# GpSimd also adds the narrow diagonal steps, their sum is multiplied two steps into the next block, and swap, row copy, loads and normalisation change engine or place

## Chip, cores, metric

One core of a Trainium2 chip runs the whole program. The metric is device microseconds of one execution, lower is better.

## What is computed

A transformer block on x of 2048 x 512: causal block-masked attention with 16 heads of 32 channels, then a mixture of 32 experts. The change touches only the attention, up to the context:

```python
q, k, v = (x @ w.T for w in (w_q, w_k, w_v))        # x is layer-normed
q, k = _rope(q), _rope(k)                            # x * cos + rot * sin, rot = halves swapped
scores = einsum('bhqd,bhkd->bhqk', q, k) * SCALE     # masked above the diagonal
attn = softmax(scores); ctx = attn @ v               # then ctx @ w_o.T, layer norm, experts
```

## The kernel before

**Projection (`project`).** The 2048 tokens go in 4 chunks of 512. A chunk has 8 slots (q and k, 4 head groups each) of 12 matmuls into a PSUM bank `a_qk`, then the values `a_v`. ScalarE (ACT) copies a bank to `a_raw` (`copy_raw`, L350), SyncE (SP) moves its two halves of 64 partitions crosswise to `a_rot` by two DMAs (`swap_halves`, L204), GpSimd (POOL) makes `a_by_cos` (L277), VectorE (DVE) multiplies `a_rot` by sin (L422, waits for the two DMAs), adds (L427), and splits the result with ACT (L356, L432). SP stores it. In the middle of the stage, at slot 16, SP also issues eight loads for the attention in one go (`load_first`). DVE's stream also holds what TensorE (PE) needs of the next chunk: `a_x` (L401) and `turned_lo` (L408), which frees the bank of the transposes L287.

**Attention (`attention`).** 16 blocks: 4 head groups times 4 chunks of 512 queries. Block b has 4, 8, 12 or 16 steps of 128 keys (160 steps in all; blocks 0, 4, 8, 12 have 4, blocks 3, 7, 11, 15 have 16). The last three steps of a block meet the diagonal and have 384, 256 and 128 columns instead of 512. A step is 4 score matmuls (L683), 4 exponentials on ACT (L737) into one of 6 `probs` buffers, 4 matmuls with the values into `pv` (L694), and the denominators `den`, in one of two ways: by 4 more matmuls with a matrix of ones (L700), or, for the steps in the list `added`, by GpSimd, which adds `probs` to `sums` (L647), which PE multiplies by ones once at the end of the block (L706). Between the scores lie the 640 `max` units of later blocks (matmul L667, reduction on DVE L770). When a block's maxima are complete, DVE negates and splits them (L778 to L786), PE turns them (L674, `turn`), and the rows go into `q_stack` by four small DMAs (L623). The six `ring` banks are handed out in turn to scores, max units and turns, so that PE comes to a stop six banks after one that ACT or DVE has not read.

The list `order`, made by `attention_order` from planned costs, is the sequence of all these items; every engine runs its own items of it in this sequence, with semaphores between them. At the end of a block, `normalise` is: ACT copies `pv` (L745) and issues the loads of the next group (3 DMAs, and 12 more after blocks 3 and 7); DVE turns `den`, takes the reciprocal, turns it back and multiplies (L803, L805, L808, L814); SP stores.

Of the kernel before, what the change touches and what calls it, by code (L numbers as in the profile page):

```python
# [18 lines left out]
P = 128  # L19
# [104 lines left out]
def load_heads(eng, to, heads_dram, s, g, c, ready):  # L124

    for r, part in enumerate(((0, 0, 1), (0, 1, 0))[s]):
# [13 lines left out]
def project(nc, signals, x_dram, identity_dram, weights, cos_dram, sin_dram, score_rows, heads_dram, rows_dram,  # L140
# [8 lines left out]
    with ExitStack() as ctx:  # L149
# [22 lines left out]
        rot_in = [signals.sem(f"a_rot_in{r}") for r in range(RING)]  # L172
# [16 lines left out]
        def _(sp):  # L189
# [8 lines left out]
            def swap_halves(slot):  # L198
                r = slot % RING
                sp.wait_ge(raw_copied, slot + 1)  # L200
                if slot >= RING:
                    sp.wait_ge(sin_done, slot - RING + 1)
                for to in (0, HALF):
                    sp.dma_start(rot[to:to + HALF, r], raw[HALF - to:P - to, r]).then_inc(rot_in[r], 16)  # L204

# [14 lines left out]
            def load_first():  # L220
                for r in (0, NG % RING):
                    sp.wait_ge(heads_out[r], 32 * len(range(r, NG + 1, RING)))
                sp.wait_ge(rows_out, 16)
                cols = slice(0, QC)
                load_heads(sp, first_q, heads_dram, 0, 0, 0, first_in)
                load_heads(sp, first_k, heads_dram, 1, 0, 0, first_in)
                load_rows(sp, first_q, rows_dram, 0, 0, first_in)
                load_rows(sp, first_k, rows_dram, 1, 0, first_in)
# [12 lines left out]
            for slot in range(N + 2):  # L241
# [3 lines left out]
                if slot < N:  # L245
                    swap_halves(slot)
# [4 lines left out]
                if slot == N // 2:  # L251
                    load_first()
# [78 lines left out]
        def _(act):  # L331
# [13 lines left out]
            def copy_raw(slot):  # L345
                act.wait_ge(projected, slot + 1)
                if slot >= RING:
                    act.wait_ge(cos_done, slot - RING + 1)
                    act.wait_ge(rot_in[slot % RING], 2 * uses(slot))
# [32 lines left out]
        def _(dve):  # L382
# [34 lines left out]
            def rope(slot):  # L417
# [3 lines left out]
                dve.wait_ge(rot_in[r], 32 * (slot // RING + 1))  # L421
# [41 lines left out]
def attention_order(steps, units, first_step):  # L463
# [10 lines left out]
    waiting = []  # L474
# [9 lines left out]

    while n <= last_unit[0]:
# [6 lines left out]
    for s, (b, i, kt, q0) in enumerate(steps):  # L492
# [16 lines left out]
    order.append(("normalise", blocks - 1))  # L509
# [4 lines left out]
def attention(nc, signals, heads_dram, rows_dram, v, first_q, first_k, ctx_dram, ident):  # L514
# [15 lines left out]
    added = [[i for i in range(steps_in[b] - QT + 1) if i % QT != QT - 1] if qc else []  # L530
# [5 lines left out]
    bank_of, use_of, uses = {}, {}, {"exp": 0, "max": 0}  # L536
    taken_by = [None] * RING
    freed_before = {}
    for what, *at in order:
        if what in ("scores", "max", "turn"):  # L540
            key, by = (what, *at), "exp" if what == "scores" else "max"
# [6 lines left out]
    with ExitStack() as ctx:  # L548
# [23 lines left out]
        negmax_done, negmax_split = signals.sem("b_negmax_done"), signals.sem("b_negmax_split")  # L572
        max_rows_set, max_rows_in = signals.sem("b_max_rows_set"), signals.sem("b_max_rows_in")
# [40 lines left out]
        def _(sp):  # L614
# [3 lines left out]
            for c in range(NQ):  # L618
                load_rows(sp, kst[1][c], rows_dram, 1, c, k_in[1][c])
            for b, (g, qc) in enumerate(blocks):  # L620
                sp.wait_ge(max_rows_set, b + 1)
                for j in range(HG):
                    sp.dma_start(qst[qc][MAX_ROW:MAX_ROW + 2, j].bitcast(F32),  # L623
                                 max_rows[j * D:j * D + 2, :].bitcast(F32)).then_inc(max_rows_in, 16)
                if b >= 2:
                    store_ctx(sp, b - 2)
# [1321 lines left out]
```

## Time and profile before

| what | us |
|---|---|
| median of 3 runs | 1916.9 (1909.63 to 1918.97) |
| the profiled execution | 1918.82 |
| its span | 1917.0 |
| PE, DVE, ACT, POOL busy in it | 1600.5, 1136.6, 785.5, 901.4 |

Busy times are of the whole span; the stages have different limits, and what waits for what is read stage by stage. Times in the rows below count from the start of the span: projection until 181, attention until 823, then norms, routing, shared and routed experts.

### The profile page before, as it was taken

How to read it: one execution, taken by the hardware profiler on the slowest of the kernel's cores; microseconds unless marked ns; L12 is line 12 of the kernel's file. 1: busy time of each engine (PE TensorE's matmuls, PEld its weight loads, DVE VectorE, ACT ScalarE, POOL GpSimd, SP SyncE). 2: the span in 40 equal slices, each digit the busy share in tenths (PEclk: the TensorE clock that was granted, in tenths of full speed). 3: DMA queues.
4: the chain of work that ended last, by engine and by line, in shares of the span. 5: the costliest groups of instructions: out<-in, count | busy, mean ns of one | idle time of the engine just before them, and what ended most of it. 6: DMA issues, size and time to landing. Idle time of an engine off the chain costs nothing. (4 is left out here: it accounts for less than half of the span.)

```text
span 1917.0 us, 27193 instructions
## 1 busy us (share of the span) xinstructions
PE 1600.5 (83%) x9010; PEld 1176.0 (61%) x9010; DVE 1136.6 (59%) x2044; ACT 785.5 (41%) x1549; POOL 901.4 (47%) x620
## 2 busy tenths in 40 slices
PE   7987489979879899868659999999799999999400
PEld 5766244445445445325548888888699999999400
DVE  7766498667667777037565554555655454555366
ACT  3322145545446556714411222121466666666211
POOL 2322025826627647825423221110567676766475
PEclk9988699889889999977679999999999999999755
DMA  6766810040040100043111010120577767676365
GB/s 206 228 182 190 159 34 26 10 111 23 24 104 24 29 28 2 12 136 118 53 49 34 17 32 18 19 59 12 181 243 231 258 225 248 229 241 207 98 197 170
DMA packets 130830, 213.98 MB, mean 112 GB/s; under 512 B 14200, under 2 KB 66680, under 8 KB 130744
## 3 DMA queue, kind: packets, MB, share of 16 engines
q1 hardware_dynamic: 97925, 135.46, 23.4%
q10 hardware_dynamic: 20547, 44.03, 8.2%
q0 software_dynamic: 12288, 33.60, 5.5%
q8 instruction: 39, 0.64, 0.1%
q14 instruction: 31, 0.25, 0.0%
HBM read 157.93 MB, written 46.74 MB: 107 GB/s over the span
## 5 line engine op out<-in xcount | busy, mean ns | idle before, releaser
L770 DVE TENSOR_REDUCE tops<-ring 128x1 f32<-128x512 f32 (+3 forms) x640 | 348.2, 604 | 155.7 <-PE ring L667 153.3
L737 ACT ACTIVATE probs<-ring 128x512 f32<-128x512 f32 (+3 forms) x640 | 303.2, 536 | 320.8 <-PE ring L683 293.2
L647 POOL TENSOR_TENSOR sums<-sums,probs 128x2048 f32<-128x2048 f32 x60 | 274.5, 4575 | 31.5 <-ACT probs L737 25.5
L667 PE MATMUL ring<-k_stack,q_stack 112*128 112x512 f32 (+2 forms) x480 | 176.0, 388 | 12.2 <-DVE tops L770 8.8
L683 PE MATMUL ring<-q_stack,k_stack 114*128 114x512 f32 (+1 forms) x480 | 181.9, 399 | 3.8 <-DVE tops L770 3.6
L647 POOL TENSOR_TENSOR sums<-probs 128x2048 f32<-128x2048 f32 x12 | 54.9, 4575 | 273.4 <-ACT probs L737 273.4
L1292 POOL DMA_INDIRECT ids_scratch<-s_token,s_slot x64 | 65.6, 1025 | 211.0 <-DMA ids_scratch<-s_token,s_slot 204.5
L683 PEld LDWEIGHTS ring<-q_stack,k_stack 114*128 114x128 f32 x480 | 90.7, 194 | 113.6 <-ACT probs L737 46.0
L694 PE MATMUL pv<-probs,v 128*32 128x512 f32 (+3 forms) x1280 | 156.7, 562 | 2.8 <-ACT probs L737 2.8
L1546 PE MATMUL e_gu<-e_xgT,e_wg 128*128 128x256 f32 (+1 forms) x1152 | 152.1, 281 | 6.0 <-POOL e_wu L1511 6.0
L1546 PE MATMUL e_gu<-e_xgT,e_wu 128*128 128x256 f32 (+1 forms) x1152 | 150.8, 280 | 0.0
L1511 POOL TENSOR_TENSOR e_wu<-e_wu_raw,e_wu 128x704 fp32r<-128x704 f32 x64 | 107.8, 1707 | 90.3 <-ACT e_wu L1588 90.2
L1546 PEld LDWEIGHTS e_gu<-e_xgT,e_wg 128*128 128x128 f32 (+1 forms) x1152 | 144.5, 181 | 9.0 <-issue 6.3
L1557 PE MATMUL e_d<-e_wd,e_hid 128*128 128x512 f32 (+1 forms) x576 | 142.3, 400 | 2.5 <-DVE e_hid L1669 2.5
L1546 PEld LDWEIGHTS e_gu<-e_xgT,e_wu 128*128 128x128 f32 (+1 forms) x1152 | 141.3, 180 | 0.0
L1078 PE MATMUL s_g<-xfT,s_wg 128*128 128x512 f32 x528 | 134.0, 402 | 6.9 <-DVEq L1370 6.9
L1515 POOL TENSOR_TENSOR e_wd<-e_wd_raw,e_wd 128x512 fp32r<-128x512 f32 (+1 forms) x96 | 133.8, 1420 | 0.0
L1383 DVE TENSOR_TENSOR s_hid_full<-s_u,s_silu 128x512 f32<-128x512 f32 x44 | 30.4, 692 | 174.0 <-ACT s_silu L1351 174.0
L1078 PE MATMUL s_u<-xfT,s_wu 128*128 128x512 f32 x528 | 130.3, 394 | 0.0
L1351 ACT ACTIVATE s_silu<-s_g 128x512 f32<-128x512 f32 x44 | 26.4, 600 | 251.7 <-PE s_u L1078 251.7
L1324 PE MATMUL s_d<-s_wd,s_hid 128*128 128x512 f32 x528 | 127.8, 391 | 0.6 <-DVE s_hid L1387 0.6
L1656 DVE TENSOR_TENSOR e_wg<-e_wg_raw,e_wg 128x704 fp32r<-128x704 f32 x64 | 57.0, 932 | 119.1 <-ACT e_wg L1588 119.1
(187 smaller groups left out, 2851.5 us busy)
## 6 DMA issues: line engine op xcount, KB each, us to landing
e_wg_raw<-in_w_gate SPq DMA_DIRECT2D x32, 704.0 KB, 4.4
e_wu_raw<-in_w_up SPq DMA_DIRECT2D x32, 704.0 KB, 5.7
y_scratch<-e_y ACTq DMA_DIRECT2D x32, 512.0 KB, 6.4
e_wd_raw<-in_w_down SPq DMA_DIRECT2D x31, 512.0 KB, 4.6
k_stack<-k_scratch ACTq DMA_DIRECT2D x42, 256.0 KB
a_rot<-a_raw SPq DMA_DIRECT2D x64, 128.0 KB, 2.8
q_scratch<-a_hilo SPq DMA_DIRECT2D x32, 256.0 KB, 2.7
k_scratch<-a_hilo SPq DMA_DIRECT2D x32, 256.0 KB, 2.4
```

The source lines that it names most:

```text
L647: pool.tensor_tensor(sums[:], so_far, probs[s % PROBS][:], ALU.add).then_inc(summed, 1)
L667: pe.matmul(out[:, 0:w], qst[qc][0:M_ROWS, j, qt % QT * P:(qt % QT + 1) * P], kst[g % 2][kc][0:M_ROWS, j, 0:w], start=True, stop=True).the ...
L683: pe.matmul(out[:, q0:QC], kst[g % 2][kt // QT][0:S_ROWS, j, kt % QT * P:(kt % QT + 1) * P], qst[qc][0:S_ROWS, j, q0:QC], start=True, stop ...
L694: last = pe.matmul(pv[j * D:(j + 1) * D, q0:QC], v[:, kt, g * P + j * D:g * P + (j + 1) * D], probs[s % PROBS][:, j, q0:QC], start=(i == 0 ...
L737: act.activation(probs[s % PROBS][:, j, q0:QC], ring[bank_of["scores", s, j]][:, q0:QC], ACT.Exp, scale=scale).then_inc(exp_done, 1)
L770: dve.tensor_reduce(tops[:, blocks[b][0] % 2, qt, j, kc:kc + 1], ring[bank_of["max", n]][:, 0:w], AX.X, ALU.max).then_inc(max_done, 1)
L1078: last = pe.matmul(bank, w[:, of_w, k], xfT[:, of_x, k, chunk * QC:(chunk + 1) * QC], start=(k == 0 and part == 0), stop=(k == KC - 1 and ...
L1324: last = pe.matmul(dp[:, t], hid[:, c % 2, of_h, t * P:(t + 1) * P], wd[b][:, of_w], start=(part == 0), stop=(part == 2))
L1511: pool.tensor_tensor(lo, raw, hi, ALU.subtract).then_inc(up_split, 1)
L1515: pool.tensor_tensor(lo, raw, hi, ALU.subtract).then_inc(down_split, 1)
L1546: last = pe.matmul(gu[0:w, n, s], weights[b][:, of_w, k, f0:f0 + w], xgT[:, of_x, k], start=(k == 0 and part == 0), stop=(k == KC - 1 and ...
L1557: last = pe.matmul(dp[:, t], hid[0:w, of_h, n, t * P:(t + 1) * P], wd[b][0:w, of_w, n], start=(n == 0 and part == 0), stop=(n == NF - 1 an ...
```

## The change

In the projection the two swapping DMAs become two ACT copies of 64 partitions straight from PSUM, ahead of the copy to `a_raw`, and `load_first` issues one DMA per slot over 8 slots. In the attention: `added` takes in the three narrow steps too (108 additions instead of 72, the new ones over the step's own columns), so those steps lose their L700 matmuls; the L706 matmuls become an item `sums`, two steps into the next block where that one has GpSimd additions of its own, at once where it has none (after blocks 3, 7, 11, 15); DVE's normalisation becomes three items between the scores of the step after; the maxima are copied by ACT instead of DVE, after score 3 of the step instead of score 1, and ACT issues the four small DMAs; all the stack loads go to SP.

```diff
@@ project
+                for to in (0, HALF):
+                    act.copy(rot[to:to + HALF, slot % RING], qk[HALF - to:P - to, slot % BANKS])\
+                        .then_inc(halves_swapped, 1)
                 act.copy(raw[:, slot % RING], qk[:, slot % BANKS]).then_inc(raw_copied, 1)
...
-                dve.wait_ge(rot_in[r], 32 * (slot // RING + 1))
+                dve.wait_ge(halves_swapped, 2 * (slot + 1))
...
-                if slot == N // 2:
-                    load_first()
+                if 0 <= slot - N // 2 < 8:
+                    load_first(slot - N // 2)
@@ attention_order
+    sums_at = {first_step[b + 1] + (2 if (b + 1) % NQ else 0): b for b in range(blocks - 1)}
...
-            if j == 1:
+            if j == HG - 1:
                 order.extend(("turn", t) for t in turn_now)
+            if parts:
+                order.append(parts.pop(0))
...
-                order.append(("normalise", steps[s - 1][0]))
+                order.append(("weighed", steps[s - 1][0]))
+            if s in sums_at:
+                order.append(("sums", sums_at[s]))
+                parts = [("normalise", sums_at[s], part) for part in range(3)]
@@ attention
-    added = [[i for i in range(steps_in[b] - QT + 1) if i % QT != QT - 1] if qc else []
+    added = [[i for i in range(steps_in[b]) if i % QT != QT - 1 or i == steps_in[b] - 1] if qc else []
...
-                    pool.tensor_tensor(sums[:], so_far, probs[s % PROBS][:], ALU.add).then_inc(summed, 1)
+                    pool.tensor_tensor(sums[:, :, q0:QC], so_far[:, :, q0:QC], probs[s % PROBS][:, :, q0:QC], ALU.add)\
+                        .then_inc(summed, 1)
...
             for b, (g, qc) in enumerate(blocks):       # SP
+                sp.wait_ge(pv_done, first_step[b] + steps_in[b])
+                if g + 1 < NG:
+                    load_stack(sp, 0, g + 1, qc)
+                if g == 0:
+                    load_rows(sp, kst[1][qc], rows_dram, 1, qc, k_in[1][qc])
+                    load_stack(sp, 1, 1, qc)
+                if qc == NQ - 1 and g + 2 < NG:
+                    for c in range(NQ):
+                        load_stack(sp, 1, g + 2, c)
                 store_ctx(sp, b)
...
+            def max_to_rows(b):                        # ACT
+                g, qc = blocks[b]
+                act.wait_ge(turned, b + 1)
...
+                act.copy(max_rows[:], ring[bank_of["turn", b]][:]).then_inc(max_rows_set, 1)
+                act.wait_ge(max_rows_set, b + 1)
+                for j in range(HG):
+                    act.dma_start(qst[qc][MAX_ROW:MAX_ROW + 2, j].bitcast(F32),
+                                  max_rows[j * D:j * D + 2, :].bitcast(F32)).then_inc(max_rows_in, 16)
```

GpSimd's first addition of a block still waits for the L706 matmuls of the block before. PE no longer waits for `ones` before its first max unit.

ACT in the projection, slots 3 and 4, before (x4 is four instructions, a_qk the PSUM bank):

```order
L350 COPY a_raw<-a_qk 128x512
L343 CAST a_xh<-a_tp 128x4x128
L356 CAST a_hilo<-a_roped 128x512
L350 COPY a_raw<-a_qk 128x512
L343 CAST a_xh<-a_tp 128x4x128
```

and in the changed kernel:

```order
L343 COPY a_rot<-a_qk 64x512 x2
L345 COPY a_raw<-a_qk 128x512
L335 CAST a_xh<-a_tp 128x4x128
L351 CAST a_hilo<-a_roped 128x512
L343 COPY a_rot<-a_qk 64x512 x2
L345 COPY a_raw<-a_qk 128x512
L335 CAST a_xh<-a_tp 128x4x128
```

Two copies per slot have come in ahead of the copy to `a_raw`.

ACT at the end of block 3 (its narrow steps, then the first steps of block 4), before:

```order
L737 ACTIVATE probs<-ring 128x128 x4
L737 ACTIVATE probs<-ring 128x512 x4
L745 COPY pv_raw<-pv 128x512
L127 DMA q_stack<-q_scratch 32x4x512 x3
L127 DMA k_stack_first<-k_scratch 32x4x512 x3
L127 DMA k_stack_1<-k_scratch 32x4x512 x3
L127 DMA k_stack_2<-k_scratch 32x4x512 x3
L127 DMA k_stack_3<-k_scratch 32x4x512 x3
L737 ACTIVATE probs<-ring 128x384 x4
```

and, in the changed kernel, from the narrow steps of block 2 into block 3:

```order
L743 ACTIVATE probs<-ring 128x384 x4
L758 CAST max_rows<-ring 128x512
L761 DMA q_stack<-max_rows 2x512 x4
L743 ACTIVATE probs<-ring 128x256 x4
L743 ACTIVATE probs<-ring 128x128 x4
L743 ACTIVATE probs<-ring 128x512 x4
L751 COPY pv_raw<-pv 128x512
L743 ACTIVATE probs<-ring 128x512 x4
```

The 15 issues behind the copy of `pv` are gone from ACT (they are on SP), and one copy with four issues stands inside the narrow steps.

PE at the end of block 1 before (the last narrow step, then L706):

```order
L694 MATMUL pv<-probs,v 32x128 x4
L700 MATMUL den<-probs,ones_d 32x128 x4
L706 MATMUL den<-sums,ones_d 32x512 x4
L683 MATMUL ring<-q_stack,k_stack_first 128x512
L667 MATMUL ring<-k_stack_1,q_stack 128x512
```

and in the changed kernel, the same last step (first five rows), and then its sum two steps on:

```order
L702 MATMUL pv<-probs,v 32x128 x4
L691 MATMUL ring<-q_stack,k_stack_first 128x512
L675 MATMUL ring<-k_stack_1,q_stack 128x512
L691 MATMUL ring<-q_stack,k_stack_first 128x512
L675 MATMUL ring<-k_stack_2,q_stack 128x512
...
L675 MATMUL ring<-k_stack_first,q_stack 128x512 x2
L702 MATMUL pv<-probs,v 32x512 x4
L717 MATMUL den<-sums,ones_d 32x512 x4
```

The denominators of the narrow step are gone, and the sum stands behind the values of two steps of block 2.

## Rows read from the trace of the kernel before

**Rows 1.** Stages: start:end, length, busy PE, PEld, DVE, ACT, POOL; PEclk, DMA share, GB/s.
```profile
0.00:181.40 181.40, 149.87 (x640) 121.35 (x640) 120.30 (x189) 60.90 (x109) 58.48 (x52) 0.94 0.65 204
181.40:227.30 45.90, 14.58 (x45) 10.52 (x45) 20.11 (x47) 0.00 (x0) 0.12 (x1) 0.57 1.01 185
403.50:546.00 142.50, 133.99 (x818) 69.34 (x822) 100.92 (x189) 76.75 (x162) 82.46 (x18) 0.93 0.16 38
```
**Rows 2.** Waits in 0 to 190 us: engine, line, releaser, total us, times, longest.
```profile
DVE a_rot L422 <- DMA a_rot<-a_raw: 32.7, 20, 8.6
PE a_v L313 <- ACT v L360: 2.7, 2, 1.5
```
**Rows 3.** Order of time around slot 16: start, length, engine, line, [idle before <-releaser].
```profile
116.05 0.69 DVE L422 TENSOR_TENSOR a_rot<-a_rot,a_sin 128x512 f32<-128x512 f32 x1 [8.64 <-DMA a_rot<-a_raw]
...
120.28 1.09 PE L287 MATMUL a_tp<-ident,a_x 128*128 128x128 f32 x4 [6.76 <-DVE a_xh L408]
...
121.02 5.35 PE L300 MATMUL a_qk<-a_xh,a_wk 128*128 128x512 f32 x12
...
126.56 3.00 PE L300 MATMUL a_qk<-a_xh,a_wk 128*128 128x512 f32 x12
```
**Rows 4.** Projection lines: duration ns least, median, most; first and last start.
```profile
L350 ACT COPY a_raw<-a_qk x32: 577/587/590, 20.1 to 164.9; 128x512 f32<-128x512 f32 x32
L277 POOL TENSOR_TENSOR a_by_cos<-a_raw,a_cos x32: 1261/1597/1824, 25.3 to 167.6; 128x512 f32<-128x512 f32 x32
```
**Rows 5.** Order of time at the start of the attention.
```profile
195.68 2.05 PE L667 MATMUL ring<-k_stack_first,q_stack 112*128 112x512 f32 x4 [6.45 <-DMA q_stack<-rows_scratch]
...
199.65 2.56 SPq L623 DMA_DIRECT2D q_stack_first<-max_rows  x4
...
205.57 0.44 PE L667 MATMUL ring<-k_stack,q_stack 112*128 112x384 f32 x1 [0.16 <-DVE tops L770]
227.30 0.29 PEld L683 LDWEIGHTS ring<-q_stack_first,k_stack_first 114*128 114x128 f32 x1 [21.54 <-DMA q_stack_first<-max_rows]
```
**Rows 6.** Order of time at the end of block 3, last row block 7.
```profile
386.92 0.83 PE L700 MATMUL den<-probs,ones_d 128*32 128x384 f32 x8
...
389.89 0.61 PE L700 MATMUL den<-probs,ones_d 128*32 128x256 f32 x8
...
392.59 0.40 PE L700 MATMUL den<-probs,ones_d 128*32 128x128 f32 x8
392.81 1.04 PE L706 MATMUL den<-sums,ones_d 128*32 128x512 f32 x8
...
402.91 1.76 ACT L737 ACTIVATE probs<-ring 128x384 f32<-128x384 f32 x4 [9.26 <-issue]
403.45 0.69 PE L683 MATMUL ring<-q_stack_first,k_stack 114*128 114x384 f32 x1 [8.16 <-ACT probs L737]
404.07 1.94 PE L694 MATMUL pv<-probs,v 128*32 128x512 f32 x8
...
557.38 0.69 PE L683 MATMUL ring<-q_stack_first,k_stack_first 114*128 114x384 f32 x1 [8.86 <-ACT probs L737]
```
**Rows 7.** GpSimd's additions, order of time, in blocks 3, 14 and 15.
```profile
380.86 4.57 POOL L647 TENSOR_TENSOR sums<-sums,probs 128x2048 f32<-128x2048 f32 x1 [0.18 <-ACT probs L737]
...
740.40 4.57 POOL L647 TENSOR_TENSOR sums<-probs 128x2048 f32<-128x2048 f32 x1 [10.88 <-ACT probs L737]
...
750.87 18.78 POOL L647 TENSOR_TENSOR sums<-sums,probs 128x2048 f32<-128x2048 f32 x4 [1.17 <-ACT probs L737]
776.20 4.59 POOL L647 TENSOR_TENSOR sums<-probs 128x2048 f32<-128x2048 f32 x1 [6.56 <-ACT probs L737]
780.94 37.44 POOL L647 TENSOR_TENSOR sums<-sums,probs 128x2048 f32<-128x2048 f32 x8
```
**Rows 8.** Two lines of the maxima: durations, and who waits.
```profile
L781 DVE CAST negmax_hi<-negmax x16: 174/412/3682, 191.6 to 764.3; 128x16 fp32r<-128x16 f32 x16
...
  PE ring L674: 17.7, 6
```

More of the change, by code:

```diff
@@ L121, with load_heads @@
 M_ROWS, S_ROWS = MAX_ROW, MAX_ROW + 2
-def load_heads(eng, to, heads_dram, s, g, c, ready):
-    for r, part in enumerate(((0, 0, 1), (0, 1, 0))[s]):
+def load_heads(eng, to, heads_dram, s, g, c, ready, rows=(0, 1, 2)):
+    for r in rows:
+        part = ((0, 0, 1), (0, 1, 0))[s][r]
         eng.dma_start(to[r * D:(r + 1) * D].bitcast(F32),
@@ L473, in attention_order @@
     order, n, spent = [], 0, 0
-    waiting = []
+    waiting, parts = [], []
     def unit():
@@ L506, in attention_order @@
             if steps[s - 1][0] != b:
-                order.append(("normalise", steps[s - 1][0]))
+                order.append(("weighed", steps[s - 1][0]))
+            if s in sums_at:
+                order.append(("sums", sums_at[s]))
+                parts = [("normalise", sums_at[s], part) for part in range(3)]
     order.append(("values", len(steps) - 1))
-    order.append(("normalise", blocks - 1))
+    order.append(("weighed", blocks - 1))
+    order.append(("sums", blocks - 1))
+    order.extend(("normalise", blocks - 1, part) for part in range(3))
     assert n == len(units) and not waiting
@@ L540, in attention @@
         if what in ("scores", "max", "turn"):
-            key, by = (what, *at), "exp" if what == "scores" else "max"
+            key, by = (what, *at), {"scores": "exp"}.get(what, what)
             bank = len(bank_of) % RING
@@ L639, in _ @@
                     pool.wait_ge(exp_done, HG * (s + 1))
+                    q0 = steps[s][3]
                     if at == 0:
@@ L654, in bank_free @@
                     by, use = freed_before[key]
-                    pe.wait_ge(exp_done if by == "exp" else max_done, use)
+                    pe.wait_ge({"exp": exp_done, "max": max_done, "turn": max_rows_set}[by], use)
                 return ring[bank_of[key]]
@@ L718, in _ @@
                     weigh_values(*at)
+                elif what == "sums":
+                    sum_the_sums(*at)
         @block.scalar
         def _(act):
-            for c in range(1, NQ):
-                load_stack(act, 1, 0, c)
-                load_rows(act, kst[0][c], rows_dram, 1, c, k_in[0][c])
-            for c in range(NQ):
-                load_stack(act, 1, 1, c)
             def exps(s, j):
@@ L749, in _ @@
                     exps(*at)
-                elif what == "normalise":
-                    b, = at
-                    g, qc = blocks[b]
-                    copy_pv(b)
-                    if g + 1 < NG:
-                        load_stack(act, 0, g + 1, qc)
-                    if qc == NQ - 1 and g + 2 < NG:
-                        for c in range(NQ):
-                            load_stack(act, 1, g + 2, c)
+                elif what == "weighed":
+                    copy_pv(*at)
+                elif what == "turn":
+                    max_to_rows(*at)
         @block.vector
@@ L820, in _ @@
                     negate_and_split(*at)
-                elif what == "turn":
-                    max_to_rows(*at)
                 elif what == "normalise":
```

105 lines of the change are left out of this document (45 added, 60 removed).

## The prediction

> **What bounds it now.** I read the stages first, since the change touches only two of them. In the projection (0 to 181 us) PE is busy 149.87 of 181.40 us, and in the middle of the attention 133.99 of 142.50 [rows 1]: both go at PE's pace, and a gain there is an idle stretch of PE taken away or work of PE removed. At the start of the attention PE is busy 14.58 of 45.90 us, with the DMA engines full (share 1.01) [rows 1]. The last block is neither: there GpSimd adds without a pause, 37.44 us for eight additions [rows 7]. Then I looked for what ends PE's idle time in each, in the waits and in order of time. After 823 us nothing is changed, and I expect nothing there.
>
> **A. Projection: about -11.** DVE waits 32.7 us in all for the swapping DMAs [rows 2], but only what reaches PE counts. The longest wait, 8.64 us, is at slot 16, where the swap is behind the eight loads of `load_first` in SP's queue. DVE is in order, so `turned_lo` is late, and PE stands 6.76 us; after it the 12 matmuls take 5.35 us at the lower clock instead of 3.00 [rows 3], with the transposes ahead of them about 2.8 lost. Two smaller stalls at the values, 2.7 us together [rows 2], come from ACT waiting for a rotation that waits for its DMA. Sum 6.8 + 2.8 + 2.7 = 12.3. The new price is two ACT copies per slot. The trace has none of 64 partitions; the same 512 columns cost 0.587 us over 128 [rows 4], and that is the value I take for each, since the columns set it (if the half of the partitions made it half, 0.29; nothing suggests more than 0.59 each). ACT then has at most 5 copies per slot, 5 x 0.587 = 2.9 us, under PE's 3.00 plus transposes [rows 3]: hidden, but barely. If that cover is gone, 0.1 to 0.3 us a slot over 32 slots, 3 to 10 us. At the very start, where DVE waits for ACT to round the weights, the two copies ahead of it (1.17 us) are on the path: +1.2. So 12.3 - 1.2 = 11, and between 1 and 13.
>
> **B. Start of the attention: about -20.** PE is out of work at 205.57 + 0.44 = 206.0 and gets its first scores at 227.30. What it waits for are four 4 KB DMAs that SP issued from 199.65 on, 2.56 us for all four [rows 5]. They are behind all the stack loads: per chunk 1 to 3 a q and a k stack of 3 x 256 KB and their rows of 128 and 144 KB, 5.4 MB, and for the second group 4 x 912 KB more, together 9.1 MB; at 185 GB/s [rows 1] that is 49 us from 181.4, which is 230, near the 227.3 seen. The change does two things. The second group's loads (3.65 MB) go behind blocks 0 to 3, and the small DMAs come from ACT's queue. If small DMAs of another queue slip between, they land some 3 us after their issue, and PE goes on without a break at 206: -21.3. If they must wait until what is under way has landed, that is 5.4 MB, 29 us from 181.4, 211: -16. I take -20, nearer to the first, since PE's units fill the time until 206 anyway. The Trainium skill (DMA: Bandwidth & Descriptors, Issuing engines are not separate DMA queues) says that DMAs of all engines run on the same 16 DMA engines and interleave, and that another issuing engine saves only issue time. By that rule alone B would be the -16 of the smaller backlog. No row of before shows a small DMA of one queue beside a backlog of another.
>
> **C. Loads off ACT after blocks 3 and 7: about -21.** ACT idles 9.26 us on its own issues, and PE stands 8.16 us there and 8.86 us after block 7 [rows 6]. PE comes back at the lower clock (eight value matmuls in 1.94 us [rows 6]), at which work took 1.8 times as long in rows 3; over the 4 to 5 us until the clock is back that loses some 2 us each time. 8.16 + 8.86 + 4 = 21. Is something else late next? SP now issues 7 loads (1.8 MB) after block 3 that block 7's first unit needs, 4 steps later. At 185 GB/s that is 10 us. The 142.5 us from 403.5 [rows 1] hold some 39 steps, 3.7 us each, so block 4's four steps, three of them narrow, cover about 13. Hidden, with 2 to 3 us to spare; if not, a stall of a few us, once.
>
> **D. Denominators of narrow steps: about -10.** In each of the 12 blocks the three L700 groups leave PE: 0.83 + 0.61 + 0.40 = 1.84 us [rows 6]. Blocks 14 and 15 go at GpSimd's pace (E). After blocks 3, 7 and 11 PE comes to the sum at once, and there GpSimd decides. Its narrow addition isn't in the trace. Wide ones take 4.58 us for 2048 elements [rows 7], and two-input ones of 512 elements 1.26 at least [rows 4]; on the line between these, 1536, 1024 and 512 elements cost 3.5, 2.4 and 1.3, with the gaps of 0.12 (eight in 37.44 us) 7.5 us together. In block 3 the last wide one ends at 385.4 [rows 7], so the narrow ones end at about 392.9, just when PE came to L706 before (392.81 [rows 6]); it would come 1.84 earlier, so it waits that long and these three blocks gain nothing. That leaves 7 blocks x 1.84 = 12.9; at the share at which PE is busy there, 0.94, and with DVE and ACT sometimes last, 10. Bounds: 0, and 18 if the additions were far cheaper.
>
> **E. The last blocks: about +11.** Block 15's nine additions run from 776.20 to 818.38, 42.2 us [rows 7], and all that PE does there is hidden behind them. New: 42.2 + 7.5 = 49.7. And their start is later. Block 14's first addition now waits for block 13's sum, which PE does behind two of block 14's steps: the values of the step whose exponentials started the addition before (about 2 us with the scores ahead of them) and its own 1.04 us, less what D saves. I put it at 742.6 instead of 740.40. Its six wide ones are then without a pause (28.1; before 769.65 - 740.40 = 29.25), then the narrow 7.5: 778.2. PE's sum takes 1.04, and block 15 runs from 779.4 to 829.1, against 818.4: +10.7. Bounds: +7.5 (no later start) and, with narrow additions as dear as wide ones (14.1 per block), +24.
>
> **F. Small things: about -2, between -12 and +12.** ACT's three issues at the other block ends go, and DVE's four operations in one piece there are cut in three; the `turn` stands later, so that part of PE's 17.7 us behind the split [rows 8] is covered by other scores; DVE loses 16 copies of `max_rows`. Against that, ACT has 16 such copies and 64 issues of 0.64 us [rows 5], 3.1 us in one piece; behind it on ACT are the exponentials, but PE has 6 banks and the values of a step (some 4 us) before it needs one. And DVE's product of `pv` now falls where GpSimd has just been let go, which is the third rival.
>
> **Sum:** -11 - 20 - 21 - 10 + 11 - 2 = -53. The profiled execution took 1918.8 us, 1.9 above the median of the runs (1916.9), which is inside their spread. 1918.8 - 53 = 1866.
>
> **Rivals.**
> 1. *GpSimd becomes the bound of more than the end.* For it: in blocks with three adds in four steps its additions stand back to back. If narrow additions cost as much as wide ones, E is +24 instead of +11, and blocks 3, 7 and 11 end 6.6 us later each, +20: 1866 + 33 = 1899. Against it: the 512-element row of 1.26 us. Chance 0.08.
> 2. *ACT is full in the projection, and its issues reach PE in the attention.* A falls to -1 (+10), and 16 pieces of 3.1 us let 1 us each through: +16. 1892. Against it: ACT is busy 60.90 of 181 us and 76.75 of 142.5 [rows 1]. Chance 0.12.
> 3. *Slower: DVE is locked out by GpSimd.* The rounding of 16 columns takes 0.17 us at best and up to 3.68 [rows 8], each time until an addition is over, and PE then stood 17.7 us at the turn. Twelve products (two inputs in SBUF) and 16 roundings can meet an addition; before, about 5 did. If 22 more met one at 3.5 us and PE stood for all, +77: 1866 + 77 = 1943. It decides from 15 of the 22. Against it: DVE has 30% to spare, and PE six banks. Chance 0.03. The Trainium skill (SBUF — State Buffer, Who interferes with whom) says that DVE and GpSimd share a port pair as an exclusive lock, for DVE operations with two SBUF inputs too, so that whoever comes second waits for the whole instruction. The roundings' rows agree.
> 4. *The loads at the start are the bound anyway* (the smaller backlog still holds the small DMAs, or chunk 2's stacks come late for block 2's units): B is -8 instead of -20, 1878. Chance 0.12.
> 5. *More comes back than counted*: F at -12 and D at -14: 1852. Chance 0.12.
>
> The forecast itself, 1857 to 1875, has 0.53. From 1848 to 1886 it takes in rivals 4 and 5, and not rivals 1 to 3, which is 0.77, and a little of rival 2's near end; I set the range at 1846 to 1888.
>
> **Chances.** A measurement here tells about 0.5% (10 us) from no change. Slower needs rival 3 or two large misses: 0.03. Within 10 us of before: 0.03. Faster: 0.94.
>
> **What would show each step.** A: no DVE wait of more than 2 us before the sin product, projection end near 170; wrong if ACT has no idle time between its copies. B: the first scores 25 us after the first unit or less, instead of 43. C: no gap of PE over 2 us behind blocks 3 and 7. D and E: 36 narrow additions near 3.5, 2.4 and 1.3 us, PE waiting 1 to 2 us at the sums of blocks 3, 7, 11, and about 18 us at the last; the stretch from the last block's first addition to the sum 50 us. F: the longest L781 still near 3.7, fewer us at the turn. The prediction fails if PE waits at every `sums`, or if the product L814 takes 4 us and more.

## The result, and the profile after

The changed kernel takes 1890.2 us in the median (1885.63 to 1891.54), the kernel before on the same chip 1914.9: a ratio of 0.987 [0.984, 0.990], 25 us less. The forecast was 1866 (1846 to 1888): the direction was right, less than half of the 53 us came, and the time lies 2 us above the range. The profiled execution has a span of 1888.3 us against 1917.0.

The stages of the changed kernel, with the columns of [rows 1] (projection; until the first scores; from the end of block 4 to the end of block 8):

```profile
0.00:171.80 171.80, 145.90 (x640) 118.05 (x640) 128.55 (x189) 99.26 (x173) 58.85 (x52) 0.98 0.48 166
171.80:198.64 26.84, 14.64 (x45) 10.69 (x45) 19.42 (x46) 0.58 (x1) 0.12 (x1) 0.69 0.97 193
378.00:521.40 143.40, 129.43 (x761) 66.30 (x761) 106.17 (x194) 80.02 (x169) 104.35 (x27) 0.96 0.30 68
```

The first two stages are 9.6 and 19.1 us shorter. In the third PE is idle 14.0 of 143.4 us. Before it was 8.5 of 142.5, in a stretch of almost as many steps that lies between the two stops for the loads (blocks 4 to 7) [rows 1]. So something new keeps PE waiting. The waits of the changed kernel between 200 and 830 us (us in total, times, longest) name it:

```profile
POOL sums L654 <- PE den L717: 59.3, 8, 10.2
PE den L717 <- POOL sums L654: 22.1, 4, 15.2
PE ring L675 <- DVE tops L782: 17.8, 15, 2.0
PE ring L691 <- DVE tops L782: 9.6, 8, 2.4
PE ring L682 <- DVE tops L782: 7.5, 3, 3.7
PE ring L682 <- DVE negmax_spread L798: 3.5, 1, 3.5
```

GpSimd stands 59.3 us for PE's sums, which it never did before, PE stands 22.1 us for GpSimd's (before 7.3, once), and 38.4 us for DVE. For DVE it stood 32.9 before, over half of it behind the rounding of the maxima (`negmax_spread`). What the later `turn` took away there has come back at other places:

```profile
PE ring L674 <- DVE negmax_spread L786: 17.7, 6, 3.5
PE ring L667 <- DVE tops L770: 9.0, 15, 1.4
PE ring L683 <- DVE tops L770: 6.2, 7, 2.2
```

The groups by line and form of the changed kernel (busy us, mean ns, idle before) and then of the kernel before:

```profile
L654 POOL TENSOR_TENSOR sums<-sums,probs 128x1536 f32<-128x1536 f32 x12 | 41.6, 3470 | 5.9 <-ACT probs L743 4.4
L820 DVE TENSOR_TENSOR ctx<-pv_raw,rden 128x512 f32<-128x512 f32 x16 | 32.7, 2041 | 0.1
L654 POOL TENSOR_TENSOR sums<-sums,probs 128x1024 f32<-128x1024 f32 x12 | 28.5, 2377 | 5.9 <-ACT probs L743 4.6
L793 DVE CAST negmax_hi<-negmax 128x16 fp32r<-128x16 f32 x15 | 25.7, 1715 | 0.5
L654 POOL TENSOR_TENSOR sums<-sums,probs 128x512 f32<-128x512 f32 x12 | 15.4, 1282 | 2.4 <-ACT probs L743 0.8
```
```profile
L781 DVE CAST negmax_hi<-negmax 128x16 fp32r<-128x16 f32 x15 | 20.2, 1350 | 0.5
L814 DVE TENSOR_TENSOR ctx<-pv_raw,rden 128x512 f32<-128x512 f32 x16 | 11.1, 692 | 0.6
```

The product of `pv` with the reciprocals takes 2.04 us in the mean in place of 0.69. It is the same instruction; what is new is what it runs beside. Block 5's product in the changed kernel, which stands in block 6, in order of time:

```profile
411.47 4.58 POOL L654 TENSOR_TENSOR sums<-probs 128x2048 f32<-128x2048 f32 x1 [5.64 <-PE den L717]
...
414.09 2.50 DVE L820 TENSOR_TENSOR ctx<-pv_raw,rden 128x512 f32<-128x512 f32 x1
...
417.11 0.44 PE L675 MATMUL ring<-k_stack,q_stack 112*128 112x384 f32 x1 [2.02 <-DVE tops L782]
```

The product ends 0.5 us after GpSimd's addition does; the `tops` reductions are behind it on DVE, and PE behind those. At the products of blocks 3, 7, 11 and 15 GpSimd is idle, and they take 0.67 to 0.69 (product and addition running into each other is called a collision below). Block 14 shows the rounding, the cast of 128x16, in the longest collision of the run (the last two rows are block 14's product, in block 15):

```profile
715.42 17.60 POOL L654 TENSOR_TENSOR sums<-sums,probs 128x2048 f32<-128x2048 f32 x4 [0.30 <-ACT probs L743]
725.02 4.41 DVE L793 CAST negmax_hi<-negmax 128x16 fp32r<-128x16 f32 x1
729.87 0.83 PE L682 MATMUL ring<-ident,negmax_spread 128*128 128x128 f32 x4 [3.51 <-DVE negmax_spread L798]
...
743.12 4.59 POOL L654 TENSOR_TENSOR sums<-probs 128x2048 f32<-128x2048 f32 x1 [4.18 <-PE den L717]
744.80 3.47 DVE L820 TENSOR_TENSOR ctx<-pv_raw,rden 128x512 f32<-128x512 f32 x1
```

The last is GpSimd's own pace, in block 7 of the changed kernel. The copy of `pv` at the end of block 6 is at 446.54:

```profile
455.79 4.57 POOL L654 TENSOR_TENSOR sums<-probs 128x2048 f32<-128x2048 f32 x1 [8.26 <-PE den L717]
460.50 45.45 POOL L654 TENSOR_TENSOR sums<-sums,probs 128x2048 f32<-128x2048 f32 x11
...
506.01 1.94 PE L717 MATMUL den<-sums,ones_d 128*32 128x512 f32 x8 [4.23 <-POOL sums L654]
```

GpSimd stands for 8.26 us, because the sum of block 6 comes two steps into block 7; then it adds 50.2 us without a pause, and PE has to wait for it. Before, block 7's additions began 5.3 us after the same copy, now 9.3.

**Where the time went**, from the copies of `pv` that end the blocks (the five last columns are the runs with these numbers below):

```
us of the blocks          before  after   3      16     13     14     15
1,2,5,6,9,10,13 together  241.7   245.9   237.4  240.2  228.3  233.9  222.2
3+4                        85.3    75.7    75.3   74.4   71.7   67.8   67.6
7+8                        87.3    74.8    75.5   73.4   70.8   66.7   66.7
11+12                      73.3    77.2    75.1   71.7   68.1   66.6   66.8
14                         36.4    44.1    39.8   37.7   36.6   36.3   36.3
15                         37.8    39.8    39.5   39.0   39.0   37.9   37.3
```

Until the end of block 0 28.9 us are gained; in 3+4 and 7+8 22.1; 11+12 loses 3.9, the seven middle blocks 4.2, block 14 7.7, block 15 2.0, and PE's wait at the last sum is 7.9 longer. After it 3.3 are gained, where the two programs are the same; nothing here says by what. -28.9 - 22.1 + 3.9 + 4.2 + 7.7 + 2.0 + 7.9 - 3.3 = -28.6, of the 28.7 between the spans.

### The profile page after: what moved, and what is told of

It is laid out like the page before. It is cut to its first block and busy times, and to the rows that moved or that the text cites. A ratio compares the mean times of both kernels' runs of the same rounds, so it can differ in the third digit from the quotient of the medians.

```text
span 1888.3 us, 26646 instructions
## 1 busy us (share of the span) xinstructions
PE 1587.3 (84%) x8721; PEld 1161.4 (62%) x8722; DVE 1157.1 (61%) x2028; ACT 831.1 (44%) x1629; POOL 987.3 (52%) x656
## 5 line engine op out<-in xcount | busy, mean ns | idle before, releaser
L654 POOL TENSOR_TENSOR sums<-sums,probs 128x2048 f32<-128x2048 f32 (+3 forms) x96 | 361.7, 3768 | 44.6 <-ACT probs L743 33.4
```

Of the source, the lines that this page charges most:

```text
L654: pool.tensor_tensor(sums[:, :, q0:QC], so_far[:, :, q0:QC], probs[s % PROBS][:, :, q0:QC], ALU.add)\
```

## The experiments

Each kernel is the changed one with the edit shown, unless said otherwise. The ratio is to the kernel before, run beside it (medians 1914.5 to 1916.3), so ratios can be compared with each other and with the changed kernel's 0.987 [0.984, 0.990].

**1 to 4, one suspect each.** The list of additions as before the change:

```diff
-    added = [[i for i in range(steps_in[b]) if i % QT != QT - 1 or i == steps_in[b] - 1] if qc else []
+    added = [[i for i in range(steps_in[b] - QT + 1) if i % QT != QT - 1] if qc else []
```


> The changed kernel with the list added as it was before the change, so the three narrow steps of a block are multiplied by PE again and GpSimd makes 72 additions. Theory L (the 1.84 us per block are a real saving of PE, but the locked product of DVE takes it back in blocks 2, 6, 10 and 14): PE gets 1.84 us back in 7 middle blocks, the lock stays, the tail loses 7.5 us of additions, block 7 its wait of 4.2 us: about 1890, within 5 us. Theory N (PE's denominators were not on the path there, nothing was saved): the middle stays, tail and block 7 give 8 to 12 us: 1880.

1882.9, 0.984 [0.983, 0.985]: the narrow additions bring nothing in the changed kernel, if anything they cost. That is nearer to theory N's 1880 than to theory L's 1890.

```diff
-    sums_at = {first_step[b + 1] + (2 if (b + 1) % NQ else 0): b for b in range(blocks - 1)}
+    sums_at = {first_step[b + 1]: b for b in range(blocks - 1)}
```


> The changed kernel with the sum of every block multiplied at once after its last step, and the normalisation in the step after it. Theory L: the product of DVE comes before GpSimd has begun the next block's additions or only at their start, takes 0.7 us in most blocks instead of 2.5, and GpSimd starts blocks 14 and 15 some 5 us earlier: 1876 to 1881. Theory N: only the tail gains, 1884 to 1886. Theory W (the two steps were needed, PE now waits for the last narrow additions at each block end, 1 to 2 us in 8 blocks): 1895.

1921.4, 1.003 [1.002, 1.005]. All three theories missed, since none saw that the product would be moved onto the start of the addition. Theory W's waits are there too: PE stands 1.3 to 1.4 us at seven of the sums and 3.7 at one. Block 5's product:

```profile
419.70 4.52 POOL L654 TENSOR_TENSOR sums<-probs 128x2048 f32<-128x2048 f32 x1 [3.73 <-ACT probs L743]
419.89 4.88 DVE L820 TENSOR_TENSOR ctx<-pv_raw,rden 128x512 f32<-128x512 f32 x1
425.42 0.80 PE L675 MATMUL ring<-k_stack,q_stack 112*128 112x512 f32 x1 [4.37 <-DVE tops L782]
```

The product, 0.2 us behind the start, now lasts the whole addition and its own 0.7. So the miss shows how the cost grows: no addition 0.69, half of one 2.50, a whole one 4.88.

The factor in the PSUM bank of `den`, so that the product reads only one operand from SBUF:

```diff
-                    dve.transpose(rden[:], rden_one[:].rearrange("p (b o) -> p b o", o=1)
+                    dve.transpose((den if (b + 1) % NQ else rden)[:], rden_one[:].rearrange("p (b o) -> p b o", o=1)
...
-                    dve.tensor_tensor(ctxs[b % 2][:], pv_raw[:], rden[:], ALU.mult)
+                    dve.tensor_tensor(ctxs[b % 2][:], pv_raw[:], (den if (b + 1) % NQ else rden)[:], ALU.mult)
...
-                        pe.wait_ge(den_read, b)
+                        pe.wait_ge(ctx_ready if b % NQ else den_read, b)
```


> The changed kernel with the turned-back reciprocal written into the PSUM bank of the denominators where the next block has additions, so that DVE's final product has one operand in SBUF instead of two. Nothing else moves, but PE's first denominators of the next block wait for the product. Theory L: the product falls from 2.5 us to 0.7 in 12 blocks, blocks 2, 6 and 10 gain 2 us each, blocks 5, 9, 13 up to 1: 1881 to 1885. Theory N: the product is short, but the time stays, 1889 to 1891. If the lock theory itself is wrong the product stays at 2.5 us.

1873.1, 0.978 [0.977, 0.980]: 17 us, more than expected. The same product, beside the same addition:

```profile
404.78 4.60 POOL L654 TENSOR_TENSOR sums<-probs 128x2048 f32<-128x2048 f32 x1 [5.59 <-PE den L717]
407.40 0.67 DVE L820 TENSOR_TENSOR ctx<-pv_raw,den 128x512 f32<-128x512 f32 x1
```

This is the run that shows the cause of the long product: same place, same addition, same arithmetic. It is the Trainium skill's rule too (SBUF — State Buffer, Who interferes with whom): a DVE instruction with two SBUF inputs contends with a GpSimd instruction that reads SBUF; one with at most one such input doesn't, outside the modes in which DVE uses both of its port pairs. The trace agrees with 2.50 and 0.67 us. The rounding has a single SBUF input and waits all the same, up to 4.41 us, so one operand outside SBUF is no remedy for every instruction; run 9 takes its only one out.

```diff
-            if j == HG - 1:
+            if j == 1:
                 order.extend(("turn", t) for t in turn_now)
```


> The changed kernel with the turn of the maxima after score 1 of the step again instead of score 3; ACT still copies the rows. Theory L gives the turn's place no part: 1889 to 1892, at most 2 us worse, since PE would wait longer for a locked rounding. Theory A (what was lost in the middle is ACT standing at the turn, in order, until PE has turned): it gets worse by the 1.5 us by which ACT comes to the turn sooner, in some 5 blocks, 1896 and more.

1910.7, 0.998 [0.997, 0.999]: the later `turn` is worth 20 us in this kernel, which is theory A's direction (1896 and more). Its waits:

```profile
ACT probs L743 <- issue: 22.3, 9, 2.6
PE ring L682 <- DVE negmax_spread L798: 11.3, 6, 4.0
```

ACT's own issues come between exponentials of one step, and PE is back at the turn for the rounding. Three of the products (of blocks 4, 8 and 12) fall differently too, 4.78 to 4.81 us in place of 2.06. How the 20 us divide among the three is not shown.

**5, the additions cut in halves** of two heads each (wait counts doubled):

```diff
+                    for h in (slice(0, HG // 2), slice(HG // 2, HG)):
+                        pool.tensor_tensor(sums[:, h, q0:QC], so_far[:, h, q0:QC], probs[s % PROBS][:, h, q0:QC], ALU.add)
```


> The changed kernel with each of GpSimd's additions cut into two of two heads each, which does the same work. Theory L (the product and the rounding of 16 columns stand on DVE until the addition under way is over, and PE behind them): the longest product falls from 3.5 to about 2.4 us and the longest rounding from 4.4 to about 2.4, since no piece is longer than 2.3 us; PE's waits at tops and behind the split shrink by a third, and the time falls to about 1880 (from 1890), although each piece costs GpSimd some 0.15 us more, 12 x 0.15 = 2 us at the end. Rival N (the collisions do not reach PE; what costs is only the longer chain of additions): 1892 to 1896, since only the 2 us at the end and the same in blocks 3, 7 and 11 are added.

1900.7, 0.990 [0.988, 0.993]: no gain, so theory L failed in this form. The products did not get shorter, 2.21 to 2.88 us in 11 of 12 cases: the one of block 5 starts just behind the start of the second half and waits for all of that. The roundings did, 2.13 at most in place of 4.41, but there a second wait has come in. At the rounding ahead of block 7:

```profile
438.18 0.88 DVE L794 CAST negmax_hi<-negmax 128x16 fp32r<-128x16 f32 x1
439.09 2.29 DVE L798 COPY negmax_spread<-negmax_hi 128x16 f32<-128x16 f32 x1
```

In the changed kernel the copy behind the rounding took 0.18 in 15 of 16 cases: once the rounding had got through, so had the copy. Here it took 2.27 to 2.31 in 8 cases, since the next half had begun in between. In all PE stands 43.9 us for DVE in this run, against 38.4.

**6 and 7, GpSimd's load, with the product from PSUM (1873.1).** 6 has the list of before. 7 keeps the changed list but for block 15, with the line `added[-1] = [0, 1, 2, 4, 5, 6, 8]`.

> The changed kernel with the product read from PSUM (1873 us in the run before) and with the list of additions as before the change. Theory G (once the product no longer collides, it is GpSimd that sets the pace of the blocks with three and four wide groups: in block 7 its additions ran 49.9 us without a pause after standing 9.7 us for the sum of block 6): the narrow steps given back to PE shorten blocks 7 and 11 by some 3 us each, blocks 6 and 10 by some 3, and the last by 7: 1850 to 1856. Rival D (the narrow additions do relieve PE once the collisions are gone, by 1.84 us in seven blocks, and cost only in the last block, 7.5): 1873 + 13 - 7.5 = about 1878.

> The changed kernel with the product read from PSUM (1873 us) and, in block 15 alone, only the first seven steps on GpSimd's list (six additions in place of twelve, the other steps' denominators on PE). Theory G says that block 15 is at GpSimd's pace: PE stood 15.2 us at the last sum. GpSimd then ends 21 us earlier, and PE has three wide and three narrow groups more, about 5 us: the last sum comes some 10 us earlier, 1863. If PE's work there were the bound, no gain: 1873 to 1878.

6: 1860.2, 0.971 [0.970, 0.973], 13 us faster: nearer to theory G. 7: 1856.2, 0.968 [0.967, 0.970], 17 us from one block's list, where 10 were expected. Block 15 is at GpSimd's pace.

**8, the projection's part alone**: the kernel before with the projection of the changed one.

> The kernel before with the projection of the changed one: the halves swapped by ACT, and the first loads spread over eight slots; the attention is as before. Term A alone is -10 (-9.6 in the traces): 1905. Rival: what A brings is given back at the start of the attention, where the loads' 9.1 MB end the wait for the first scores and start earlier by the same 9.6 us, so it should not be; but if the DMA rate there fell, 1911 to 1914.

1904.1, 0.994 [0.993, 0.996]: -12, term A.

**9 and 10, the rounding too from PSUM.** Both have the product from PSUM. The negated maxima go to the bank of the block's last unit (the diff leaves out the semaphores that keep the bank from PE until they are split):

```diff
+                negmax = ring[bank_of["max", n]][:, 0:QT * HG].rearrange("p (t j) -> p t j", j=HG)
...
-                dve.tensor_copy(negmax_hi[:], negmax[:]).then_inc(negmax_done, 1)
+                dve.tensor_copy(negmax_hi[:], negmax).then_inc(negmax_done, 1)
...
-                dve.tensor_copy(lo_hi[:, :, :, 0], negmax_hi[:].bitcast(F32)).then_inc(negmax_split, 1)
+                dve.tensor_copy(lo_hi[:, :, :, 0].bitcast(F32R), negmax).then_inc(negmax_split, 1)
```
10 has short lists as well:
```diff
+    for b in range(NQ - 1, len(blocks), NQ):
+        added[b] = [i for i in range(steps_in[b] - QT + 1) if i % QT != QT - 1]
+    added[-2] = [i for i in range(steps_in[-2] - QT + 1) if i % QT != QT - 1]
+    added[-1] = [0, 1, 2, 4, 5, 6, 8]
```


> The kernel with the product read from PSUM (1873 us), and in it also the negated maxima kept in the PSUM bank of the block's last unit, so that the rounding of 16 columns and the two operations behind it read PSUM and no longer two places in SBUF. Theory L (these roundings of 0.5 to 4.2 us stand for GpSimd's additions, and PE behind them, in that run 2.15 to 3.27 us at seven blocks, 18 us with nothing counted for the lower clock after them): no rounding above 0.3 us, these waits are gone, 1850 to 1858. Rival N (PE has nothing better to do there, since GpSimd sets the pace of blocks 2, 3, 6, 7, 10, 11, 14 and 15 and what is gained is lost behind it): at least 1868, with longer waits of PE at the sums of blocks 3, 7 and 11.

> The same, and GpSimd's lists cut where it sets the pace: blocks 3, 7, 11 and 14 as before the change, block 15 with its first seven steps only; the narrow steps stay on GpSimd in the eight other blocks with a list. Block 15 alone gave 17 us (1873 to 1856). In blocks 3, 7 and 11 giving the narrow steps back took off 4.7 to 6.8 us each in the run with the list of before. Theory: the run above minus 17 minus about 14, 1820 to 1830. Rival: the terms overlap, since PE's work is the bound once the waits are gone; 1835 to 1845.

9: 1865.2, 0.973 [0.971, 0.975]. All roundings take 0.17 or 0.18 us and only 2.0 us of PE's waits behind them are left, yet that gives 8 us and not 15 to 23: PE's waits at the sums grow from 27.8 us to 34.8. Both theories held a part. 10: 1822.1, 0.950 [0.949, 0.952], as expected.

**11, the second group's keys loaded at once**, 3.65 MB right behind the first group's, in place of behind blocks 0 to 3.

> The changed kernel, with the second group's keys and their rows (3.65 MB) loaded by SP right behind the first group's, as before the change, in place of behind blocks 0 to 3; ACT still issues the small DMAs of the maxima. It tells apart the two ends of term B. If small DMAs of ACT's queue slip between whatever waits in SP's queue: first scores as after the change, 17 us after 181, and 1890. If they wait until what was issued before them has landed: PE gets its first scores about 20 us later, at 215 to 220, and 1908 to 1910.

1886.3, 0.984 [0.982, 0.986], and the first scores are not later. Of this run, and of the changed kernel:

```profile
187.51 3.05 ACTq L761 DMA_DIRECT2D q_stack_first<-max_rows  x4
...
198.31 0.80 PE L691 MATMUL ring<-q_stack_first,k_stack_first 114*128 114x512 f32 x1 [4.63 <-DMA q_stack_first<-max_rows]
```
```profile
188.57 3.00 ACTq L761 DMA_DIRECT2D q_stack_first<-max_rows  x4
...
198.64 0.79 PE L691 MATMUL ring<-q_stack_first,k_stack_first 114*128 114x512 f32 x1 [3.90 <-DMA q_stack_first<-max_rows]
```

So putting off the second group's keys is not what brings the early scores. The run is a weaker test than its expectation says: SP issues these keys from 187 to 207 us, most of them behind the small DMAs and not ahead of them. About 6 MB had been issued when the last small DMA was, and 5.2 MB had moved when the scores began (in the changed kernel 5.4 and 5.2), so the small DMAs overtook less than 1 MB. The kernel before says more. Most of its loads of the keys were issued by ACT, in a queue of their own (q10; SP's is q1). The bytes of the two queues in 181.4 to 227.3 us, and from then to 240:

```profile
q10 hardware_dynamic: 2809, 5.12, 59.9%
q1 hardware_dynamic: 1876, 3.36, 40.9%
...
q10 hardware_dynamic: 458, 0.83, 26.6%
q1 hardware_dynamic: 16, 0.02, 0.5%
```

When the small DMAs landed there, SP's queue was empty and ACT's went on for 0.83 MB. They had waited for the loads ahead of them in their own queue and not for all 9.1 MB.

**12 and 16, the sum one step in**, with the product from PSUM and alone:

```diff
-    sums_at = {first_step[b + 1] + (2 if (b + 1) % NQ else 0): b for b in range(blocks - 1)}
+    sums_at = {first_step[b + 1] + (1 if (b + 1) % NQ else 0): b for b in range(blocks - 1)}
```


> The kernel with the product read from PSUM (1873 us), its sums multiplied one step into the next block in place of two. Theory G says that GpSimd, which starts a block's additions only behind the sum of the block before, is let go too late in the blocks where it sets the pace (9.7 us idle ahead of block 7): it starts about 3 us earlier, and blocks 3, 7, 11 and 15 end about 3 us earlier; PE's waits at the sums of blocks 1, 2, 5 and so on are still near zero: 1860 to 1866. Rival W: PE comes to the sums before GpSimd is done and waits 1 to 2 us at nine of them: 1873 to 1885.

> The changed kernel with nothing changed but the sums, one step into the next block in place of two. The parts of normalisation then go to DVE about one step earlier, the product some 3 us after GpSimd has begun its first addition, as before, so it still waits 2 us. By theory G the earlier start helps here too: 1872 to 1882. By the collisions alone it depends on where each falls: 1885 to 1895, no gain.

12: 1852.0, 0.966 [0.965, 0.968]. 16: 1870.3, 0.976 [0.975, 0.978]. A step earlier is worth 20 us with or without the product's collision; theory G had 7 to 18. In run 16, around block 7 (end of block 6 at 440.9):

```profile
445.84 4.58 POOL L654 TENSOR_TENSOR sums<-probs 128x2048 f32<-128x2048 f32 x1 [3.85 <-PE den L717]
```

GpSimd starts 4.9 us after the copy in place of 9.3. And its additions lie elsewhere against the next rounding: the ones ahead of blocks 7, 11 and 15 took 0.69, 0.69 and 0.65 us in the kernel before, 2.62, 2.63 and 4.41 in the changed one, and 0.68, 0.67 and 0.67 in run 16. So a part of the 20 us are collisions; run 13 below has the step without any.

**13 to 15, both costs gone**: product and rounding from PSUM, the sum one step in; 14 with the list of before, 15 with the short lists of 10.

> Product and rounding read from PSUM (1865 us), and the sums one step into the next block in place of two. If the two costs (collisions with GpSimd; GpSimd let go late) stand beside each other, their gains add: one step gave 21 us where the product alone read PSUM, so 1844. Rival: they are largely one cost, since the late start is what puts an addition over the rounding of the next block (before the change that rounding took 0.69 us in block 5, after it 3.3 to 4.2), so with the rounding out of the way the earlier start gives less: 1850 to 1856.

> The run above with the list of additions as before the change: term D and E with nothing else in their way. By my terms (D 13 at most in seven blocks, E 7.5 in the last) it would be slower than the run above by 3 to 6 us. Theory G (narrow additions lengthen GpSimd's chain also in blocks 3, 7 and 11, where it sets the pace, and in 14): faster by 3 to 8 us.

> Product and rounding from PSUM, short lists in blocks 3, 7, 11, 14 and 15 (1822 us), and the sums one step in. With the short lists PE waits at no sum and GpSimd has 5 to 10 us to spare in each block, so that an earlier start brings little: 1816 to 1822; if PE comes to the sums before GpSimd is done, 1 us each, 1830.

13: 1849.0, 0.965 [0.963, 0.966]. It lies between its two expectations (1844 if the costs add, 1850 to 1856 if they are largely one), nearer to the second. Against run 9, where nothing collides either, the step alone is worth 16 us, 11 of them in PE's waits at the sums (34.8 to 23.7). 14: 1833.7, 0.957 [0.956, 0.959], 15 us faster than 13 where theory G had 3 to 8 and my terms 3 to 6 slower. 15: 1815.1, 0.948 [0.946, 0.949], just below its range and the best, 5% under the kernel before. PE's wait at the sum of block 7 in run 13, and its last one in 13 and 14:

```profile
484.33 1.94 PE L716 MATMUL den<-sums,ones_d 128*32 128x512 f32 x8 [2.86 <-POOL sums L653]
...
750.43 1.94 PE L716 MATMUL den<-sums,ones_d 128*32 128x512 f32 x8 [15.17 <-POOL sums L653]
```
```profile
737.97 1.94 PE L716 MATMUL den<-sums,ones_d 128*32 128x512 f32 x8 [7.30 <-POOL sums L653]
```

In 14 and 15 PE waits at none of the others, and in 15 at the last neither. From the end of block 4 to the end of block 8 of run 15 PE is busy 125 of 129.5 us:

```profile
361.00:490.50 129.50, 125.24 (x785) 65.58 (x785) 97.55 (x192) 79.34 (x169) 96.74 (x24) 1.00 0.28 64
```

**Product and step are two costs, and they add; rounding and step overlap.** Product in SBUF and from PSUM: 0.987 and 0.978 with two steps, 0.976 and 0.966 with one. The ratio falls by 0.009 and 0.010 for the product, by 0.011 and 0.012 for the step. The rounding adds clearly to that only while the sums are late: 0.978 to 0.973 (8 us) with two steps, 0.966 to 0.965 (3 us, intervals overlap) with one.

## Why the prediction was wrong, step by step

The forecast was -53, the span fell by 28.7. Of the difference 14 us are in the seven middle blocks (D), 7 in the last two with the last sum (E), and 4 in 11+12 (D's zero); 2 are in A and B, the 2 of F are not seen apart, and C and the stages after the attention gave 4 more than forecast.

- **A, right**: -9.6 in the trace, -12 alone (run 8), -11 predicted. PE's idle time in the projection fell by 5.6 us and its busy time by 4.0, where I had 8.3 and 2.8. The copies of 64 partitions took 0.581 us, as I took them from the 128-partition row, and PE's longest wait for `a_xh` fell from 6.76 to 4.1 us.
- **B, right in size** (-19.1, against -20), partly by luck: first scores 26.8 us after the first unit, where I had named 25 as the limit. The small DMAs landed 7 us behind their last issue and not 3, and PE stood 3.9. What made up for it is that the first unit no longer waits for `ones`, 2.7 us that I had not counted, if the scores follow it one for one. The first unit before and after, in stages that begin at 181.40 and 171.80:

```profile
184.16 5.06 PE L667 MATMUL ring<-k_stack_first,q_stack_first 112*128 112x128 f32 x16 [9.59 <-POOL ones_d L635]
...
171.85 5.34 PE L675 MATMUL ring<-k_stack_first,q_stack_first 112*128 112x128 f32 x16 [6.85 <-PEq L150]
```

I had read the small DMAs of before as lying behind all 9.1 MB. They lay behind SP's share (3.4 MB moved in its queue from 181.4 on), beside ACT's. The second group's loads need not have been put off (run 11). That ACT's queue brings the gain fits both kernels, but no run leaves the small DMAs with SP and changes nothing else. What I had cited for B, that another issuing engine saves only issue time (the Trainium skill, DMA: Bandwidth & Descriptors, Issuing engines are not separate DMA queues), does not fit the two queues of before, of which one was empty while the other still had 0.83 MB to move.
- **C, right in its mechanism, priced low**: both gaps of PE over 8 us are gone, and blocks 3+4 and 7+8 fell by 9.6 and 12.5 us while 11+12, without such loads, rose by 3.9. If the new costs are the same in all three pairs, C alone is some 30 us (22.1 and twice 3.9), or 25 by run 14, where they fell by 17.5, 20.6 and 6.7; I had 21. One term was short: after the stop PE ran at a granted clock of 0.50 (the lower level) from 403.5 to 409 us, and I had taken 4 to 5 us. The loads of block 7 came in time.
- **D, failed.** I had seven blocks gain 10 us together; they lost 4.2. The durations were right (3.47, 2.38, 1.28 us for 3.5, 2.4, 1.3) and so was PE's relief: run 15 against 14, whose middle blocks differ in this list, has 11.7 us less in them. What was missing stood in the third rival at 0.03, though in run 3 it was worth 17 us: the product, moved onto GpSimd's first addition in 12 blocks, and the reductions behind it. I priced it all or nothing, 22 collisions of 3.5 us with PE standing for every one or none; it came as 12 products longer by 1.4 to 2.8 us, 21.6 us in all, and without them the kernel is 17 us faster.
- **D's zero in blocks 3, 7 and 11, and F, failed.** I took GpSimd's additions of block 3 from the kernel before and only added the narrow ones behind them. The start moves too: GpSimd may not write `sums` before the old ones are multiplied, and that is two steps later now. I had charged this delay to block 14 alone, 2.2 us. Runs 12 and 16 price one of the two steps at 20 us, run 13 against run 9 at 16 with no collision in it. Run 14 against 13 adds that the narrow steps of blocks 3, 7 and 11 cost 9.5 us where I had written none.
- **E, mis-sized**: +17.6 from block 13's end to the last sum, not +10.7. Block 15's chain was 49.9 us as predicted (49.7); block 14, 7.7 us longer, holds the rest: its additions began 6.9 us behind the end of block 13 (before 3.4; I had allowed 2.2 more), and then came the rounding of 4.41 us. Block 15's began 2.2 us later behind block 14 as well.
- **The rivals**: no single one came. What came is the mechanism of the first (GpSimd the bound in blocks 3, 7, 11 and 15) and of the third (collisions) at part of their prices. Both were worked out alone, and each was found unlikely at its full price. The second's (ACT full) did not come: A is there whole, and the `turn` with its issues, at its new place, is a gain (run 4).

## What to carry to other kernels

A moved instruction takes on new neighbours in time. Before it is costed at its old duration, list what the other engine of a shared path runs at the new place, and whether both its inputs are in SBUF; here one operand in PSUM was worth 17 us. When a consumer is held back to spare one engine a short wait, follow the buffer it frees to the producer: here two steps of delay let GpSimd start 4 us later in blocks where it had no slack. And a collision costs what is left of the other's instruction, so each meeting is to be priced at about half of that instruction (here 1.8 us in the mean, beside additions of 4.58), and not at all or nothing.

## What the runs showed of the hardware

- A DVE product of 128x512 with two SBUF inputs lasts 0.69 us alone, 2.05 to 3.47 when it starts inside a GpSimd addition of 4.58 us, 4.88 when it starts with it, and 0.67 to 0.69 with one input in PSUM. The rounding of 128x16, which has one input, went from up to 4.41 us to 0.17 with that in PSUM. The cost is on GpSimd's side too: eight additions behind such a product took 4.79 to 4.86 us, while none in run 3 took more than 4.60.
- Cutting the GpSimd instruction in two did not help a chain of two such DVE instructions: 0.88 + 2.29 us in place of one wait.
- Four DMAs of 4 KB from ACT's queue landed within 7 to 8 us of their last issue, with SP's loads going on around them (5.4 MB, or 9.1 issued in part after them). In SP's queue, behind its share of 9.1 MB, they took 25 us [rows 5] and landed when that queue was empty, with 0.83 MB of ACT's still to come.
- An ACT copy of 64x512 takes as long as one of 128x512: 0.581 and 0.587 us.
